# Weight roundings and subtractions moved between chunks, outputs at other spans, and both ends reordered, in a recommendation kernel

## The edit

Four of the seven late weight parts (layer 2, parts 1 to 3, and layer 3) are subtracted in chunks 6 to 8 instead of chunk 3, and three of them rounded in chunks 6 and 7 instead of 2 and 3. The outputs get one span for each layer of each pair; only one output of pair 0 stays at the end of chunk 3, where there were five. Tile 1 is spread in chunk 2 rather than 3. In chunk 3 VectorE multiplies for chunk 4 after slot k = 2, and sums the chunk at the usual place. At the start the direct transposes go ahead of those of the pair weights, and the first half of these is used on its own. At the end the last chunk is copied and summed in two halves and reduced on TensorE, and seven of the eight logits are formed ahead of the last tail products.

```diff
--- before.py
+++ after.py
@@ -70,37 +70,29 @@
 def slots():
 
     jobs = {(n, k): [] for n in range(NC) for k in range(KT)}
-    late = {2: (0, 2), 3: (1, 0), 4: (3, 3), 5: (3, 6), 6: (4, 0), 8: (6, 1)}
+    late = {2: (0, 2), 3: (1, 0), 4: (3, 0), 5: (3, 3), 6: (4, 0), 8: (6, 1)}
     for n in range(2, NC):
         jobs[late.get(n, (n - LEAD, 5))].append(("xt", n))
     jobs[0, 2].append(("bt",))
     for t in range(NT):
-        early = {0: (1, 0), 1: (3, 4), 3: (9, 4)}
+        early = {0: (1, 0), 1: (3, 2), 2: (8, 3), 3: (9, 4)}
         jobs[early.get(t) or ((4 * t - 1, 3) if t % 2 == 0 else (4 * t - 3, 1))].append(("dn", t))
-    cost = {1: 11 * K1 // K1, 2: 3 * K1, 3: 3 * K2}
-    pause = 20
-    for i, (first, last) in enumerate(((4.0, 10.4), (10.6, 18.2), (18.4, 25.9), (26.3, 31.6))):
-        at = 0
-        ahead = 5 if i == 0 else 0
-        work = sum(cost[n] for n, m in OUTS[ahead:]) + 2 * pause
-        for o, (n, m) in enumerate(OUTS):
-            if o < ahead:
-                jobs[3, KT - 1].append(("out", i, n, m))
-                continue
-            if n > 1 and m == 0:
-                at += pause
-            slot = int(KT * (first + (last - first) * at / work))
+    spans = (((3.86, 8.0), (8.6, 10.8), (11.2, 11.7)), ((12.2, 14.8), (15.3, 17.8), (18.3, 18.9)),
+             ((19.1, 21.8), (22.2, 24.7), (25.1, 25.7)), ((26.1, 28.4), (28.7, 30.8), (31.1, 31.7)))
+    for i, layers in enumerate(spans):
+        for n, m in OUTS:
+            first, last = layers[n - 1]
+            slot = int(KT * (first + (last - first) * m / (K1, K2, K3)[n - 1]) + 0.01)
             jobs[divmod(slot, KT)].append(("out", i, n, m))
-            at += cost[n]
     return jobs
 
 
 JOBS = slots()
-SPREAD = {{1: (3, 0), 2: (5, 6), 3: (9, 0)}.get(t, (4 * t - 4, 3)): t for t in range(1, NT)}
-REST = {{1: (3, 5), 2: (6, 0), 3: (9, 0)}.get(t, (4 * t - 3, 0)): t for t in range(1, NT)}
+SPREAD = {{1: (2, 3), 2: (5, 6), 3: (9, 0)}.get(t, (4 * t - 4, 3)): t for t in range(1, NT)}
+REST = {{1: (3, 0), 2: (6, 0), 3: (9, 0)}.get(t, (4 * t - 3, 0)): t for t in range(1, NT)}
 HIGHS = {(0, 4): [(1, 2)], (0, 6): [(1, 3)], (1, 3): [(2, 0)], (1, 6): [(2, 1)],
-         (2, 3): [(2, 2)], (2, 6): [(2, 3)], (3, 0): [(3, 0)]}
-LOWS = {(3, 0): [(1, 2), (1, 3), (2, 0), (2, 1)], (3, 4): [(2, 2), (2, 3), (3, 0)]}
+         (6, 2): [(2, 2)], (6, 5): [(2, 3)], (7, 4): [(3, 0)]}
+LOWS = {(3, 0): [(1, 2), (1, 3), (2, 0)], (6, 5): [(2, 1)], (7, 2): [(2, 2)], (7, 5): [(2, 3)], (8, 4): [(3, 0)]}
 EARLYK = 2
 PIECES = [(1, 0, K1 // 2), (1, K1 // 2, K1 // 2), (2, 0, K2)]
 
@@ -264,6 +256,7 @@
         ql_done = sem("ql_done")
         grp_done = sem("grp_done")
         x1_done = sem("x1_done")
+        a_done = sem("a_done")
         xy_done = sem("xy_done")
         acc_done = sem("acc_done")
         red_step = sem("red_step")
@@ -471,7 +464,7 @@
                 mm(a[:, :], AL[p, k, :], h, start=False, stop=False)
                 mm(b[:, :], BH[p, k, :], h, start=k == 0, stop=False)
                 if ready is not None:
-                    pe.wait_ge(ready, 2)
+                    pe.wait_ge(ready, 1)
                 mm(b[:, :], BL[p, k, :], h, start=False, stop=False)
 
             def low_products(n, k):
@@ -484,7 +477,9 @@
 
             def tail_products(n):
                 a, b, t = psA[n % 2], psB[n % 2], TH[n % 2]
-                mm(a[:, :], AH[0:KR, KT, :], t[:, 0, :], start=False, stop=True)
+                last = mm(a[:, :], AH[0:KR, KT, :], t[:, 0, :], start=False, stop=True)
+                if n + 1 == NC:
+                    last.then_inc(a_done, 1)
                 mm(b[:, :], BH[0:KR, KT, :], t[:, 0, :], start=False, stop=False)
                 mm(b[:, :], BH[0:KR, KT + 1, :], t[:, 1, :], start=False, stop=True).then_inc(grp_done, 1)
 
@@ -509,22 +504,23 @@
                     last = mm(ps[:, 0:PW], v, xh[:, k, :], start=False, stop=k == kk - 1)
                 last.then_inc(out_full, 1)
 
-            turned_pairs()
             pe.wait_ge(ef_dve, 1)
             direct(S0, psA[1])
             pe.wait_ge(ef_act, 1)
             direct(R0, psB[1])
+            turned_pairs()
             pe.wait_ge(ef_dve, 2)
             direct(S1, psD)
             x_transpose(1)
             pe.wait_ge(a_lo, 3)
-            pe.wait_ge(bt_hi, 2)
+            pe.wait_ge(bt_hi, 1)
             pe.wait_ge(first_hi, 1)
             high_products(0, 0, bt_lo)
             pe.wait_ge(ef_dve, 3)
             direct(S3, psO[0])
             pe.wait_ge(first_lo, 1)
             low_products(0, 0)
+            pe.wait_ge(bt_lo, 2)
             pe.wait_ge(ef_act, 2)
             direct(R1, psO[1])
             pe.wait_ge(qh_done, 1)
@@ -545,7 +541,12 @@
                     for k in range(K3):
                         mm(psD[:, t:t + 1], A3[:, k, h], prm[:, WO + k:WO + k + 1], start=k == 0, stop=False)
                     pe.wait_ge(red_step, 6 * (NPAIR - 1) + 2 * (t % 2 + 1))
-                mm(psD[:, t:t + 1], red[:, t, :], ones[:, :], start=t < NT - 2, stop=True).then_inc(fin_ps, 1)
+                last = mm(psD[:, t:t + 1], red[:, t, :], ones[:, :], start=t < NT - 2, stop=t < NT - 1)
+                if t == NT - 1:
+                    for d in range(DG):
+                        pe.wait_ge(xy_done, NC + d // 2)
+                        last = mm(psD[:, t:t + 1], x1[:, d * P:(d + 1) * P], ones[:, :], start=False, stop=d == DG - 1)
+                last.then_inc(fin_ps, 1)
 
             for n in range(NC):
                 if n >= 2:
@@ -567,11 +568,10 @@
                             for kind, *which in JOBS[n, k]:
                                 run[kind](*which)
                     if n + 1 == NC and ks[0] == 4:
-                        for t in range(NT - 2):
+                        pe.wait_ge(out_free, NOUT * NPAIR)
+                        for t in range(NT - 1):
                             logits(t)
-            pe.wait_ge(out_free, NOUT * NPAIR)
-            for t in (NT - 2, NT - 1):
-                logits(t)
+            logits(NT - 1)
 
         @block.scalar
         def _(act):
@@ -606,10 +606,10 @@
             act.wait_ge(t_ps, 3)
             square(copy, 2).then_inc(t2_act, 1)
 
-            def high_pairs():
-                for j, ks in enumerate(HALVES):
-                    act.wait_ge(bt_ps, j + 1)
-                    copy(BH[:, ks, :], psO[j][0:KM, 0:(ks.stop - ks.start) * P]).then_inc(bt_hi, 1)
+            def high_pairs(j):
+                act.wait_ge(bt_ps, j + 1)
+                ks = HALVES[j]
+                copy(BH[:, ks, :], psO[j][0:KM, 0:(ks.stop - ks.start) * P]).then_inc(bt_hi, 1)
 
             def high_tail():
                 act.wait_ge(bt_ps, 3)
@@ -675,9 +675,10 @@
             spread_x(0, DG, DG)
             act.wait_ge(dir_ps, 1)
             copy(S[0][0:KR, 0, :], psA[1][0:KR, :]).then_inc(s_sb, 1)
-            high_pairs()
+            high_pairs(0)
             act.wait_ge(first_mul, 1)
             copy(QHb[0][0:KR, 0, :], Qb[0][0:KR, 0, :]).then_inc(first_hi, 1)
+            high_pairs(1)
             act.wait_ge(dir_ps, 3)
             copy(S[0][0:KR, 1, :], psD[0:KR, :]).then_inc(s_sb, 1)
             empty_xt(1)
@@ -696,43 +697,46 @@
             act.wait_ge(aff, 3)
 
             def copy_sum(n):
-                act.wait_ge(grp_done, 4 * n + 4)
+                if n + 1 < NC:
+                    act.wait_ge(grp_done, 4 * n + 4)
+                else:
+                    act.wait_ge(a_done, 1)
                 if n and (n - 1) % NG:
                     act.wait_ge(acc_done, 3 * ((n - 1) // NG) + (n - 1) % NG)
                 elif n:
                     act.wait_ge(xy_done, n)
-                copy(x1[:, :], psA[n % 2][:, :]).then_inc(x1_done, 1)
+                if n + 1 < NC:
+                    copy(x1[:, :], psA[n % 2][:, :]).then_inc(x1_done, 1)
+                else:
+                    for h in (slice(0, PW), slice(PW, CW)):
+                        copy(x1[:, h], psA[n % 2][:, h]).then_inc(x1_done, 1)
 
             for n in range(NC):
                 for k in range(KT):
-                    turns = {0: 0, 1: "s", 2: 1, 4: 2} if n < 2 * NG else {2: 0, 3: "s", 5: 1, 6: 2}
-                    if n + 1 < NC and n != JOIN and k in turns:
+                    turns = {0: 0, 1: "s", 2: 1, 4: 2} if n < JOIN else {3: 0, 4: "s", 5: 1, 6: 2} if n == JOIN \
+                        else {0: 0, 1: "s", 2: 1, 4: 2} if n < 2 * NG else {2: 0, 3: "s", 5: 1, 6: 2}
+                    if n + 1 < NC and k in turns:
                         round_high(n + 1, n + 1, turns[k])
                     if (n, k) in SPREAD:
-                        spread_x(SPREAD[n, k], 0, DG)
-                        spread_dnn(SPREAD[n, k])
+                        t = SPREAD[n, k]
+                        spread_x(t, 0, DG)
+                        if t > 1:
+                            spread_dnn(t)
                     if (n, k) in REST and n != JOIN:
```

(51 more changed lines are left out.)

## What the kernel has to compute

```
linear = dense_x @ dense_W + dense_b + lin_emb[fld, discrete_x].sum(axis=1)
x_embeds = emb_W[fld, discrete_x]
h = concat([x_embeds.reshape(B, -1), dense_x], axis=1)
h = relu(bn(h @ W1 + b1)); h = relu(bn(h @ W2 + b2)); h = relu(bn(h @ W3 + b3))   # 1024, 512, 256
dnn = h @ Wout + bout
x0 = concat([x_embeds, dense_x[:, :, None] * dense_proj], axis=1)
xj = x0
for W in (cin_W0, cin_W1, cin_W2):
    xj = einsum('bcd,bnd,fcn->bfd', xj, x0, W)
    p_list.append(xj.sum(axis=-1))
out = linear + dnn + concat(p_list, axis=1) @ cin_out_W + cin_out_b
```

## Baseline

| | |
|---|---|
| median of 3 runs | 462.11 us (461.21 to 462.84) |
| the profiled execution | 462.67 us, its span 460.8 us |
| TensorE (PE) busy | 437.6 us, 95% |
| VectorE (DVE) busy | 383.8 us, 83% |
| ScalarE (ACT) busy | 234.0 us, 51% |
| GpSimd (POOL) busy | 252.6 us, 55% |
| granted TensorE clock, mean | 0.998 |

### Its profile

How to read it: one execution, slowest core, us unless ns; L and a number is a source line. 1 busy time by engine, 2 the same in 40 slices (tenths; PEclk the granted TensorE clock), 3 DMA queues, 4 the chain that set the end, 5 groups by cost and what they waited for, 6 DMA issues and landing times.

```text
span 460.8 us, 6631 instructions
## 1 busy us (share of the span) xinstructions
PE 437.6 (95%) x2367; PEld 378.3 (82%) x2367; DVE 383.8 (83%) x441; ACT 234.0 (51%) x344; POOL 252.6 (55%) x213
## 2 busy tenths in 40 slices
PE   1998989889999999999999999999999999999996
PEld 1997777678888878888888888888888878888985
DVE  5457889999886999998988999898877999787682
ACT  1155566646363664557445564655444555544440
POOL 5777878878877887777847884587600000000000
PEclk9999999999999999999999999999999999999999
DMA  8991544353566656666655666566655455554300
GB/s 300 376 324 23 161 125 115 85 150 105 155 153 176 174 163 157 165 174 153 167 153 160 168 171 169 166 161 162 170 170 169 129 149 162 169 156 134 109 1 2
DMA packets 46924, 71.77 MB, mean 156 GB/s; under 512 B 9287, under 2 KB 17835, under 8 KB 46890
## 3 DMA queue, kind: packets, MB, share of 16 engines
q1 hardware_dynamic: 40234, 69.51, 48.6%
q0 software_dynamic: 6656, 1.82, 5.6%
HBM read 66.34 MB, written 4.96 MB: 155 GB/s over the span
## 4 chain that ended last, share of the span: by engine, by line
PE 63%; DVE 15%; ACT 7%; issue 6%; DMA 5%; SPq 3%; DVEq 0%; ACTq 0%
DVE Qb L875 6%; PE psA L480 6%; PE psB L481 6%; PE psA L471 6%; PE psA L470 6%; PE psB L475 6%; PE psB L472 6%; PE psO L509 6%; PE psO L506 6%; PE psO L508 5%; ACT QHb L655 3%; DMA R<-XD 3%; PE psA L413 2%; DVE QLb L885 2%; PE psB L413 2%
## 5 line engine op out<-in xcount | busy, mean ns | idle before, releaser
L391 POOL DMA_INDIRECT E<-in_table,idx x208 | 252.3, 1213 | 78.9 <-issue 62.4
L655 ACT CAST QHb<-Qb 127x1024 fp32r<-127x1024 f32 (+1 forms) x95 | 99.8, 1050 | 129.1 <-DVE Qb L875 127.7
L885 DVE TENSOR_TENSOR QLb<-Qb,QHb 127x1024 fp32r<-127x1024 f32 (+1 forms) x95 | 116.1, 1230 | 19.4 <-ACT QHb L655 18.9
L875 DVE TENSOR_TENSOR Qb<-R,S 127x1024 f32<-127x1024 f32 (+1 forms) x93 | 113.6, 1221 | 18.0 <-PE psB L481 10.4
L470 PE MATMUL psA<-QHb,AH 127*128 127x512 f32 (+1 forms) x192 | 76.5, 398 | 5.4 <-ACT QHb L655 4.2
L480 PE MATMUL psA<-QLb,AH 127*128 127x512 f32 (+1 forms) x192 | 75.6, 394 | 1.6 <-DVE QLb L885 1.4
L471 PE MATMUL psA<-QHb,AL 127*128 127x512 f32 (+1 forms) x192 | 75.2, 392 | 0.0
L481 PE MATMUL psB<-QLb,BH 127*128 127x512 f32 (+1 forms) x192 | 75.0, 391 | 0.0
L475 PE MATMUL psB<-QHb,BL 127*128 127x512 f32 (+1 forms) x192 | 74.9, 390 | 0.0
L472 PE MATMUL psB<-QHb,BH 127*128 127x512 f32 (+1 forms) x192 | 74.9, 390 | 0.0
L661 ACT ACTIVATE A<-psO,shift,scale 128x256 f32<-128x256 f32 x56 | 31.6, 564 | 52.6 <-PE psO L509 52.3
(11 more groups left out here) (164 smaller groups left out, 675.0 us busy)
## 6 DMA issues: line engine op xcount, KB each, us to landing
R<-XD SPq DMA_DIRECT2D x93, 234.0 KB
S<-XD SPq DMA_DIRECT2D x62, 234.0 KB
TRS<-XD SPq DMA_DIRECT2D x78, 80.0 KB
XD<-X SPq DMA_DIRECT2D x62, 78.0 KB
TQ<-XD SPq DMA_DIRECT2D x26, 156.0 KB
E<-in_table,idx POOLq DMA_INDIRECT x208
w1raw<-in_w1c SPq DMA_DIRECT2D x3, 832.0 KB, 11.8
d1raw<-in_W SPq DMA_DIRECT2D x1, 2048.0 KB, 19.7
```

The source lines that it names most:

```text
L391: pool.indirect_dma_start(E[p][:, ND + f, :], None, table, bass.IndirectOffsetOnAxis(ap=idx[:, t, f:f + 1], axis=0), element_offset=f * V ...
L655: copy(grouped(c, g, QHb, QHs)[p, :, :], grouped(c, g, Qb, Qs)[p, :, :]).then_inc(qh_done, 1)
L875: last = tt(Qb[g][p, :, :], R[p, g:g + 1, :].broadcast_to([p.stop, 2, CW]), S[c % 2][p, :, :], ALU.mult)
L885: last = tt(grouped(c, g, QLb, QLs)[p, :, :], grouped(c, g, Qb, Qs)[p, :, :], grouped(c, g, QHb, QHs)[p, :, :].bitcast(fp32), ALU.subtract)
```

## Expected

TensorE was taken as the bound in the steady part, with time to win only where it waits; 2.6 us around chunk 3, 0.7 at the start and 1.4 at the end sum to 4.7 us, giving 457.4 us, range 455.4 to 460.2.

## Measured

Change in run time: +1.2%.

| | before | changed |
|---|---|---|
| median | 461.68 us (4 runs, 461.21 to 462.84) | 466.66 us (4 runs, 465.79 to 468.44) |
| ratio | | 1.0116, 95% interval 1.0093 to 1.0138 |
| the profiled execution, its span | 462.67, 460.8 us | 468.44, 466.6 us |
| granted TensorE clock, mean | 0.998 | 0.988 |

What follows compares the result with a forecast made beforehand.

Steps and rivals of the forecast that it cites:

- 5.3 us of postponed outputs: Around chunk 3: four layer 1 outputs that filled TensorE's wait come later, a cost of about 5.3 us within the net.
- TensorE is the bound in the steady part, and time can come only from where it waits: From 200 to 300 us TensorE is always busy, its work unchanged; gains come only from its waits, the largest around chunk 3.
- 2.6 us net around chunk 3: Four subtractions (4.7 us) leave, VectorE gains 2 to 3 us more, outputs lose 5.3; net 2.6 us with tile 1's spread.
- The moved subtractions as the strongest way to lose: Chunks 6 to 8 delayed by the full 4.7 us, chunks 4 and 5 waiting too: 463.5 us; slower overall given 0.05.
- 0.7 us at the start: Seven transposes go behind those feeding the first product, whose awaited rounding stands behind one copy instead of two: 0.7 us.
- 1.4 us at the end: Addition, halving and last reduction leave the chain; overlapping halves save a little more, logits moved ahead give it back: 1.4 us.

## Looking back

### Why the prediction was wrong, and what costs the time

The forecast was 457.4 us, range 455.4 to 460.2 us; the kernel takes 466.66 us against 461.68 us before. **The main cause is that the outputs of the dense network were postponed, and the step that failed is the price put on that.** The outputs are work that TensorE can do while it waits for a chunk's operands. Before, 184 of their matmuls were done by the start of chunk 9, in the changed kernel 112, yet chunk 9 starts no sooner than 161.30 us (162.21 us before). The prediction counted 5.3 us of postponed outputs, inside a net gain of 2.6 us; the runs show a net loss of 7.7 us by the start of chunk 9. The 72 that are missing, 8.6 us at 0.12 us each, come later, where TensorE is busy without a break, and there they cost their full price: 8.6 us less the 0.9 us gained is 7.7 us. Less about 1.8 us that the kernel before lost in two waits after that point (ended at 168.00 and 379.04 us), and 0.2 us won at the end, this leaves about the 5.8 us by which the span grew.

The kernel before, with nothing changed but the slots of the outputs (and of tile 2's transposes, with the roundings that stand behind the outputs), took 469.93 us (ratio 1.0177): that one part is worth about 8 us of loss, and the rest of the change wins about 3 us back. Its wait before chunk 4 grew from 1.61 to 6.89 us, by just the 44 output matmuls at 0.12 us that had covered it. With the outputs brought forward in the changed kernel, the weights still out of chunk 3 but in chunks 4 to 6, and tile 2 spread sooner, the time was 462.69 us (ratio 1.0026).

Point by point:

- *TensorE is the bound in the steady part, and time can come only from where it waits.* Right, and its other half was missed: time can also be lost by taking work away from where it waits. The prediction counted 5.3 us of postponed outputs at the end of chunk 3, but put the 28 matmuls more that leave chunks 4 to 8 (72 in all, less 44) at nothing, and took it that a lead won in chunk 3 is kept. TensorE was busy for 61.62 of the 62 us from 100 to 162 us before, but in part because the outputs filled it: with the outputs alone postponed it is busy for 59.30 us there, in the changed kernel for 56.11. The lead was not kept either. From VectorE's first multiplication for chunk 6 to that for chunk 9 passed 40.5 us before and 45.1 us after, so of the 5.45 us that VectorE was ahead at chunk 6 only 0.85 us were left:

```profile
117.93 1.23 DVE L875 TENSOR_TENSOR Qb<-R,S 127x1024 f32<-127x1024 f32 x1 [0.66 <-issue]
158.43 1.22 DVE L875 TENSOR_TENSOR Qb<-R,S 127x1024 f32<-127x1024 f32 x1
```

```profile
112.48 1.23 DVE L879 TENSOR_TENSOR Qb<-R,S 127x1024 f32<-127x1024 f32 x1 [2.41 <-DMA R<-XD]
157.58 1.22 DVE L879 TENSOR_TENSOR Qb<-R,S 127x1024 f32<-127x1024 f32 x1
```

- *2.6 us net around chunk 3.* This step failed too. Chunk 4 starts 6.57 us sooner, and 44 output matmuls (5.28 us) are not done by then: 1.3 us, of which 0.8 us came from ahead of chunk 3. That leaves 0.5 us. VectorE was free at 87.27 us, as reckoned. But it could not multiply before 89.16 us, because the factors of chunk 4 landed only then: the copy of the fields began at 80.68 us, and of the two factors S landed at 87.70 us and the first part of R at 89.08 us, by their semaphore events. The prediction freed one engine and did not ask what was released next.
- *The moved subtractions as the strongest way to lose.* The rival was priced at 463.5 us and named the outputs as missing filler, but only beside the subtractions. With the subtractions and roundings put back alone the kernel took 473.37 us, so their move gains about 6 us, given the new spans. In part the rival came true: with the outputs alone postponed, chunk 6 to chunk 9 took VectorE 42.2 us (115.02 to 157.20), so of the 4.6 us by which the changed kernel is slower there about 2.9 us come with the rest of the change, and three of the four moved subtractions, of 1.2 us each, lie in that stretch. So part of what their move won at chunk 4 was given back before chunk 9. Likewise, with the factors of chunk 8 fetched sooner, VectorE ran from 138.99 to 154.26 us with one gap of 0.52 us for chunk 9's turn, and two moved subtractions of 1.2 us each are in that stretch.
- *0.7 us at the start.* The mechanism was right: the first product's wait for its rounding fell from 1.12 to 0.34 us. The first product came at 40.48 us instead of 41.66, and chunk 1 started 0.8 us sooner (53.54 and 54.35 us). Not all of this is shown to be the change: with the start left as it was and the outputs alone postponed, chunk 1 started at 53.79 us.
- *1.4 us at the end.* Mis-sized: 0.2 us. From the last product of groups 0 to 2 to the last sum passed 5.7 us before and 5.5 us after. The chain from the tail products did shorten, from 4.4 to 3.5 us. But one logit of 0.7 us moved ahead of them, and the eight small matmuls that reduce the halves took 1.85 us.

The wait that stands out in the profile, 3.93 us before chunk 8's transpose and half clock behind it, is a symptom. With tile 2 spread sooner it went, the clock stayed up there, and the time was 468.11 us (ratio 1.0137). With an activation's low part moved behind a multiplication it fell to 0.60 us, and the time was 467.23 us (ratio 1.0103). In both the wait came back as 2.9 to 3.0 us in chunk 8, and chunk 9 began at 160.90 and 161.10 us. The clock was at half for 6.8 us in the changed kernel, for 3.4 us in the first of these two and for 10.2 us in the second (the very end of each left out), not always at the same place, and chunk 9 began at nearly the same time: what TensorE lost there did not set it.

What sets that pace is partly shown. With the fields of chunk 8 copied 7.3 us sooner, chunk 9 began at 159.56 us instead of 160.90, and the time came down by 2.0 us (466.11 after 468.11 us, intervals overlapping); so the fetching of factors is a part, and VectorE's own work is the next bound. How much of the rest is ScalarE's place in the order was not tried. Of the about 3 us that the rest of the change wins, the moved weights win about 6, so what else was changed costs about 3: with the weights put back alone the kernel took 473.37 us (1.0188 to 1.0293), with the outputs alone postponed 469.93 us (1.0148 to 1.0206), and these two differ in the order of chunk 3, the sooner spread and transposes, and both ends. The intervals overlap, and which of these costs the time was not tried. With outputs and weights both back the kernel took 467.70 us, from a new wait of 6.64 us: five outputs at the end of chunk 3 need ScalarE to empty their two banks, and it had roundings ahead that wait for VectorE.

ScalarE and VectorE each did what stood next in their order, ready or not; the spread of tile 2 was held 6.4 us with its data landed (118.28 to 124.72 us). The Trainium skill, page "PSUM — Partial Sum Buffer", section "Engine vs sequencer instructions", says that the queues of these engines are strict FIFO, first in, first out; the rows agree.

### What to carry to other kernels

A busy engine is not proof that it is the bound: where deferrable work, filler, covers its waits, moving that work away uncovers them. Before postponing filler, ask when the next milestone can start without it (here chunk 9, near 161 us in most of these kernels), and keep the filler ahead of that. When an experiment removes the largest wait and the total stays, compare such a milestone and the work done by it, not the waits; and when an engine is freed, look up when its operands land, and whether the work taken from it comes back before the milestone.

### What the runs showed of the hardware

- The granted clock fell to half after some waits and not after others of the same length. Before chunk 4 TensorE waited 2.64 us in the changed kernel and 2.60 us with tile 2 spread sooner; the mean clock from 86 to 100 us was 1.00 and 0.88. With the outputs brought forward a wait of 2.17 us there was enough, and 3.4 us at half clock came with it:

```profile
90.78 0.69 PE L463 MATMUL psA<-QHb,AH 117*128 117x512 f32 x1 [2.17 <-ACT QHb L655]
```

```profile
90.87:94.28 3.41, 3.41 (x9) 2.67 (x10) 3.41 (x4) 1.60 (x3) 2.80 (x3) 0.50 0.28 66
```

- After the wait of 3.93 us products of 512 columns started 0.43 us apart instead of 0.23, and the mean clock was 0.71 from 120 to 130 us. The Trainium skill, page "TensorE: Matmul & The Clock Gate", section "Part 1: The HAM clock gate (the "warmup" mystery)", gives the two levels, 1.2 and 2.4 GHz; the rows agree, at about half the pace.
- The way of a chunk's fields through DRAM is long: for chunk 4, 7.0 us from the start of ScalarE's copy (80.68 us) to the landing of S (87.70 us), of which 1.80 us are shown as the write and 3.59 us as the load; the first part of R, loaded by the same queue behind S, landed 1.4 us later.
- Matmuls with one output column are not free at an end: eight took 1.85 us in all, part of it waiting for the second half.
